# Sparse attention in a two-layer kernel: one more copy out of PSUM, transposes issued earlier, loads on another queue

## The chip, the cores and the metric

The program runs on one core of a Trainium2 chip. The metric is the time of one execution on the device in microseconds (us). PE is the tensor engine, DVE the vector engine, ACT the scalar engine, POOL the GpSimd engine and SP the sync engine, which here only issues transfers.

## The reference, cut to what matters

The whole network is a butterfly feed-forward layer, a state-space layer, the feed-forward layer again, a routed expert layer, an attention layer and the expert layer once more, on 2 x 2048 tokens of width 256. The change touches the attention layer alone:

```python
x = x + 0.5 * _L1_ffn_ref(_layernorm(x), ...)          # experts; their sum is added in the next stage
x = x + _L1_attn_ref(_layernorm(x), L1_attn_w_qkv, L1_attn_w_out)
# inside: 16 heads of 16, q, k, v = layernorm(x) @ w_qkv.T
mask = causal & (abs(row - col) <= 128 | col % 64 == 0)
attn = softmax(where(mask, q @ k.T * 16 ** -0.5, -inf))
out = (attn @ v) @ w_out.T
```

## The kernel before

Each engine has an instruction stream of its own, written out by hand as a function per block; the streams meet only at semaphores. A block (the fold, the layers, each half of the attention) ends when all engines have ended it, so blocks do not overlap. `attention` (L2475) calls two blocks.

**`qkv_block` (L1823)** goes over eight blocks of 512 tokens. For block i the vector engine adds the two expert results to x (`combine`, L1927, eight instructions on `got` and `x`), takes the statistics, normalises into `xn`; PE turns `xn` (L142); ACT and DVE split the turned activations into a high and a low part (L151, L102); PE multiplies (`project`, L1983: q, k, then v), with three products for each full one. ACT copies q whole and the high parts of q and k out of PSUM (`take_qk`, L1959), DVE the low parts (`lows`, L1914) and v (`take_v`). SP stores the high and low parts to `q_parts` and `k_parts` in DRAM, one transfer of 256 KB for each part and each half of the 256 features. q has the order high, low, high, so six transfers for q and four for k per block (`store`, L1873). `high` and `low` have two buffers; their reuse waits on `stored`. SP also issues the loads of x and of the two expert results (`load`, L1856, three transfers of 512 KB) and the store of x. All of these stand in SP's one stream, in this order for iteration i: load(i+2), store_x(i+1), store(i). `x` and `got` have three buffers.

**`attend_block` (L2013)** goes over 32 tiles of 128 queries. Each has four groups of four heads (`gr` 0 to 3), and the stages of neighbouring groups and tiles overlap. In group gr of tile t PE issues in this order:

- `scores` of the next group into `S_ps` (two buffers); in gr 3 these are `scores_strided(t+1)` (the sparse columns, `Ss_ps`) and then `scores(t+1, 0)`
- gr 0: `turn_O(t-2)`; gr 1: `turn_strided(t-1)`; gr 3: `flatten_O(t-1)`, which turns the unnormalised sums back; all of these write `T_ps[1]`
- `turn_P(.., 0)`: transposes of the probabilities of the previous group's first half into `T_ps[0]`
- `gather_V` of the group before that (probabilities times v into `O_ps`); in gr 1 also `gather_strided`
- `turn_P(.., 1)`: the second half into `T_ps[1]`
- gr 0: `project_out(t-2)` into `T_ps[0]`

DVE takes the row maxima (`maxima`, L2169), makes the shifts (L2177), shifts the strided scores (`shift_strided`, L2180, in gr 2, after `maxima(t, 3)` and before `take_PT0(t, 1)`), copies `T_ps[0]` out (`take_PT0`, L2189), copies the sums (`take_O`), normalises (`normalise`, L2200, in gr 3, straight out of `T_ps[1]`) and adds the residual (`output`). ACT does the exponentials (`exps`, L2263), copies `T_ps[1]` out (`take_PT1`, L2277, after the exponentials of the next group; `take_PTs`; `take_OT`, L2288) and copies the next queries. SP loads the windows of keys and queries for a tile by eight transfers (`load_qk`, L2100), four of 256 KB and four of 128 KB.

The waits that the steps below lean on: `turn_P(t, gr, 0)` waits until group gr-1 has been copied out of `T_ps[0]` (`PT0_taken`, L2351), `turn_O` waits for `on_ready` and for `PT1_taken` up to gr 2 of the tile before (L2405, L2406), `turn_P(.., 2, 1)` waits for `on_ready` (L2359).

Of the kernel before, what the change touches and what calls it, by code (L numbers as in the profile page):

```python
# [19 lines left out]
P = 128  # L20
# [1802 lines left out]
def qkv_block(nc, g, a, qkv, x_in, done_dram, x_out, q_parts, k_parts):  # L1823
# [5 lines left out]
    with ExitStack() as ctx:  # L1829
# [25 lines left out]
        def _(sp):  # L1855
            def load(i):  # L1856
                if i >= NB:
                    sp.wait_ge(x_stored[i % NB], 16 * (i // NB))
                    sp.wait_ge(s["ln"], LN_OPS * (i - NB + 1))
                sp.dma_start(x[i % NB][:], tiles(x_in, i)).then_inc(x_loaded[i % NB], 16)  # L1860
                for j in range(TOPK):
                    sp.dma_start(got[i % NB][:, j], tiles(done_dram, j * NBLK + i)).then_inc(fetched[i % NB], 16)

            load(0)
            for name, t in w.items():
                sp.dma_start(t[:], a[name].rearrange("(k p) n -> p k n", p=P)).then_inc(w_in, 16)
            load(1)
# [21 lines left out]
            for i in range(NBLK):  # L1889
                if i + 2 < NBLK:  # L1890
                    load(i + 2)
# [6 lines left out]
            for n in range(2):  # L1898
                for p in range(2):
                    sp.wait_ge(stored[n][p], 16 * NBLK // 2 * KD * (3 - n))  # L1900
# [12 lines left out]
        def _(dve):  # L1913
            def lows(i):  # L1914
                for m in range(2 * KD):
                    dve.wait_ge(qk_taken, 2 * KD * i + m + 1)
                    if i >= 2:
                        dve.wait_ge(stored[m // KD][i % 2], 16 * KD * (3 - m // KD) * (i // 2))
# [36 lines left out]
        def _(act):  # L1955
# [3 lines left out]
            def take_qk(i, b):  # L1959

                for m in range(2 * KD):
# [6 lines left out]
                    if i >= 2:  # L1968
                        act.wait_ge(stored[m // KD][i % 2], 16 * KD * (3 - m // KD) * (i // 2))
# [6 lines left out]
            for i in range(LAST):  # L1976
                take_qk(i, i // BPB)
# [35 lines left out]
def attend_block(nc, g, a, qkv, q_parts, k_parts, x_in, x_out):  # L2013
# [9 lines left out]
    with ExitStack() as ctx:  # L2023
# [26 lines left out]
        OU = r.sb("OU", [P, NGR, P])  # L2050
        on = r.sb("on", [P, D])
# [8 lines left out]
                 "PT1_taken PV_done O_ready O_taken O_flat rdens on_ready O_turned OT_taken out_ready o_ready xr_in "  # L2060
# [6 lines left out]
        QK_IN = 16 * 8  # L2067
# [25 lines left out]
        def _(sp):  # L2093
# [6 lines left out]
            def load_qk(t, p, b):  # L2100
                wait(sp, "S_ready", NGR * (t - 1))
                for o in range(2):
                    for half in range(2):
# [4 lines left out]
                        q3 = q_parts.rearrange("(j o r) t -> o r j t", o=2, r=3 * HD)[o]  # L2108
# [488 lines left out]
```

## Time and profile before

| | us |
|---|---|
| median of 3 runs | 3295.17 (3292.82 to 3295.32) |
| profiled execution | 3293.37 |
| its span | 3291.6 |
| `qkv_block`, from its first transfer to its end | 2010.3 to 2178.6 |
| `attend_block` | 2178.6 to about 2750.4 |

| engine | busy us | share of the span |
|---|---|---|
| PE | 2659.4 | 81% |
| DVE | 1921.7 | 58% |
| ACT | 1724.4 | 52% |
| POOL | 1366.4 | 42% |

Busy shares are means over stages of very different kinds. What the change touches lies within the 740 us of the two attention blocks, and has to be read from them. Times in the rows further down count from the start of the span.

### The profile page before, as it was taken

What the parts mean: (1) busy time and instruction counts of PE and PEld (TensorE: products, weight loads), DVE (VectorE), ACT (ScalarE), POOL (GpSimd) and SP (SyncE); (2) the same over time, 40 slices, a digit from 0 to 9 for tenths busy, and PEclk for the clock granted to TensorE, in tenths of its full rate; (3) what the DMA queues carried; (4) which work ended last, traced back from release to release, by engine and by line L of the source; (5) the groups of instructions that cost most, each with busy time, mean ns of one, the idle gap of its engine ahead of it and who ended that gap; (6) DMA issues with size and microseconds to landing.
All of it is one profiled execution on the core that took longest, in us unless ns stands there. A gap on an engine that the chain in (4) does not pass through costs nothing. (4 is left out here: it accounts for less than half of the span.)

```text
span 3291.6 us, 54380 instructions
## 1 busy us (share of the span) xinstructions
PE 2659.4 (81%) x20561; PEld 2182.1 (66%) x20624; DVE 1921.7 (58%) x3154; ACT 1724.4 (52%) x3178; POOL 1366.4 (42%) x744
## 2 busy tenths in 40 slices
PE   1797957888888886998499996748888887399993
PEld 1687825665666665797389995536666666389992
DVE  7653218888888897654533334636666665533334
ACT  1542428888998896542154542226555562254540
POOL 6110019889888895111267761000000001276750
PEclk7898978999999999997599998779999996599996
DMA  6112742233323331115323224765555556223316
GB/s 247 65 46 64 212 93 58 64 91 79 74 58 68 78 79 59 39 33 193 101 86 102 86 62 133 259 165 112 110 113 113 108 99 206 83 81 105 100 49 212
DMA packets 280768, 344.02 MB, mean 105 GB/s; under 512 B 29939, under 2 KB 222325, under 8 KB 277844
## 3 DMA queue, kind: packets, MB, share of 16 engines
q1 hardware_dynamic: 262484, 297.59, 33.8%
q0 software_dynamic: 12288, 31.60, 3.0%
q10 hardware_dynamic: 5760, 11.57, 0.9%
q8 instruction: 162, 2.65, 0.3%
q14 instruction: 74, 0.61, 0.1%
HBM read 234.37 MB, written 108.02 MB: 104 GB/s over the span
## 5 line engine op out<-in xcount | busy, mean ns | idle before, releaser
L933 POOL TENSOR_TENSOR mam_dBu<-mam_Bq,mam_dtu 128x1024 f32<-128x1024 f32 x256 | 603.0, 2387 | 36.2 <-DVE mam_h L1094 20.5
L1094 DVE TENSOR_TENSOR_SCAN mam_h<-mam_dA_ps,mam_h_last,mam_dBu 128x512 f32<-128x512 f32 x384 | 466.1, 1266 | 63.1 <-ACT mam_dA_ps L993 42.6
L1191 PE MATMUL mam_hT_ps<-g_ident,mam_h 128*128 128x128 f32 x2048 | 330.7, 297 | 73.2 <-ACT mam_hT L1006 70.2
L1191 PEld LDWEIGHTS mam_hT_ps<-g_ident,mam_h 128*128 128x128 f32 x2048 | 272.4, 196 | 163.0 <-ACT mam_hT L1006 116.9
L993 ACT ACTIVATE mam_dA_ps<-mam_dt,g_neg_A 128x512 f32<-128x512 f32 x512 | 364.8, 713 | 19.1 <-DVE mam_h L1094 17.8
L1713 ACT ACTIVATE expert_hid_high<-expert_h_ps,expert_b 128x512 fp32r<-128x512 f32 x256 | 176.1, 688 | 352.0 <-PE expert_h_ps L98 325.4
L1006 ACT COPY mam_hT<-mam_hT_ps 128x512 f32<-128x512 f32 x512 | 307.5, 601 | 62.5 <-PE mam_hT_ps L1191 62.0
L102 DVE TENSOR_TENSOR expert_hid_low<-expert_h_ps,expert_hid_high 128x512 fp32r<-128x512 f32 x256 | 177.1, 692 | 231.8 <-ACT expert_h_ps L1713 231.8
L1339 POOL TENSOR_TENSOR route_rstd<-route_mv,g_minus_half 128x4 f32<-128x4 f32 x16 | 19.4, 1214 | 678.0 <-DVE route_mv L1355 678.0
L2269 ACT ACTIVATE att_probs<-att_S_ps,att_shift 128x256 f32<-128x256 f32 x512 | 200.6, 475 | 190.9 <-DVE att_shift L2177 187.4
L96 PE MATMUL expert_y_ps<-expert_w_high,expert_hid_high 128*128 128x256 f32 x1024 | 285.9, 279 | 0.0
L97 PE MATMUL expert_y_ps<-expert_w_high,expert_hid_low 128*128 128x256 f32 x1024 | 283.5, 277 | 0.0
L98 PE MATMUL expert_y_ps<-expert_w_low,expert_hid_high 128*128 128x256 f32 x1024 | 283.3, 277 | 0.0
L1632 POOL DMA_INDIRECT done<-expert_y,g_send x128 | 127.5, 996 | 217.5 <-DVE expert_y L1746 203.2
L96 PE MATMUL expert_h_ps<-expert_xT_high,expert_w_high 128*128 128x512 f32 x512 | 201.9, 394 | 7.4 <-DVE expert_xT_low L102 7.4
L98 PE MATMUL expert_h_ps<-expert_xT_low,expert_w_high 128*128 128x512 f32 x512 | 203.4, 397 | 0.0
L97 PE MATMUL expert_h_ps<-expert_xT_high,expert_w_low 128*128 128x512 f32 x512 | 202.7, 396 | 0.0
L2173 DVE TENSOR_REDUCE att_top_w<-att_S_ps 128x4 f32<-128x1024 f32 x128 | 156.8, 1225 | 75.7 <-PE att_S_ps L2344 75.2
L1622 POOL DMA_INDIRECT expert_x<-rows,g_fetch x128 | 131.8, 1030 | 163.2 <-issue 95.9
L1746 DVE TENSOR_TENSOR expert_y<-expert_y_ps,expert_b 128x256 f32<-128x256 f32 x128 | 54.5, 426 | 239.9 <-PE expert_y_ps L98 239.9
L97 PEld LDWEIGHTS expert_y_ps<-expert_w_high,expert_hid_low 128*128 128x128 f32 x1024 | 192.6, 188 | 0.1
L98 PEld LDWEIGHTS expert_y_ps<-expert_w_low,expert_hid_high 128*128 128x128 f32 x1024 | 192.5, 188 | 0.0
(312 smaller groups left out, 6748.1 us busy)
## 6 DMA issues: line engine op xcount, KB each, us to landing
mam_Bq<-bc_T SPq DMA_DIRECT2D x32, 1024.0 KB, 12.9
att_Kw<-k_parts SPq DMA_DIRECT2D x128, 256.0 KB, 4.9
proj_T<-inp_o SPq DMA_DIRECT2D x16, 1024.0 KB, 6.1
done<-g_zeros SPq DMA_DIRECT2D x32, 512.0 KB, 7.7
expert_w<-in_fc_T_dram SPq DMA_DIRECT2D x16, 1024.0 KB, 5.1
expert_w<-in_fc_dram SPq DMA_DIRECT2D x16, 1024.0 KB, 5.7
att_qz<-q_parts SPq DMA_DIRECT2D x128, 128.0 KB, 5.5
mam_hs<-proj_T SPq DMA_DIRECT2D x8, 1030.0 KB, 6.1
```

The costliest lines, as they stand in the source:

```text
L96: nc.tensor.matmul(out, lhs[0], rhs[0], start=start, stop=False)
L97: nc.tensor.matmul(out, lhs[1], rhs[0], start=False, stop=False)
L98: return nc.tensor.matmul(out, lhs[0], rhs[1], start=False, stop=stop)
L102: return engine.tensor_tensor(low, x, high.bitcast(F32), ALU.subtract)
L933: nc.gpsimd.tensor_tensor(dBu[b // 2 % NB][:], Bq[q][:, m:m + 2, :], dtu[:, k:k + 1, :].to_broadcast([P, 2, BLK]), ALU.mult)\
L993: nc.scalar.activation(dA_ps[b % NA][:], dt[c % 2][:, k, :], ACT.Exp, scale=g["neg_A"][:, k, st:st + 1]).then_inc(s["dA_ready"], 1)
L1006: nc.scalar.copy(hT[e % NT_][:], hT_ps[e % NP][:]).then_inc(s["hT_taken"], 1)
L1094: nc.vector.tensor_tensor_scan(h[U % NH][:, m, :], dA_ps[b % NA][:], dBu[b // 2 % NB][:, m % 2, :], first, ALU.mult, ALU.add).then_inc(s[" ...
L1191: t = nc.tensor.transpose(hT_ps[e % NP][:, j * P:(j + 1) * P], flat[:, tile * QS + j::NTB], g["ident"][:])
L1713: nc.scalar.activation(h, h_ps[n % NHP][:], ACT.Relu, bias=b1[e % 2][:, m:m + 1], scale=1.0)\
L2173: nc.vector.tensor_reduce(top_w[:, h], S_ps[gr % 2][:], AX.X, ALU.max).then_inc(s["tops"], 1)
L2269: nc.scalar.activation(probs[gr][:, h, :], S_ps[gr % 2][:, h, :], ACT.Exp, bias=shift[:, hh:hh + 1], scale=0.25).then_inc(s["exp_done"], 1)
```

## The change

It has these parts, all in the two attention blocks.

1. In `qkv_block` the loads of x and of the expert results are issued by ACT: load(0) and load(1) at its start, load(i+2) at the head of iteration i, ahead of `take_qk(i)`. SP starts with the weights.
2. q is stored as high and low only: four transfers for q and four for k per block, so eight in place of ten; `q_parts` shrinks from 3D to 2D rows.
3. `load_qk` builds the order high, low, low, high from it on loading: for each half, one transfer of 32 rows and two of 16 in place of two of 32 (ten transfers per tile in place of eight, the same bytes).
4. A new ACT step `take_flat(t-1)` in gr 3, ahead of the exponentials, copies `T_ps[1]` (128x512) to a new SBUF tile `flat`; `normalise` reads `flat`. `turn_P(.., 2, 1)` waits for `flat_taken` in place of `on_ready`.
5. In gr 3 PE issues `turn_P(t, 2, 0)` first, ahead of `scores_strided` and `scores`.

```diff
         @block.sync
-            load(0)
             for name, t in w.items():
                 sp.dma_start(t[:], a[name].rearrange("(k p) n -> p k n", p=P)).then_inc(w_in, 16)
-            load(1)
...
-                for n, dram, pad, order in ((0, q_parts, 0, (high[i % 2], low[i % 2], high[i % 2])),
-                                            (1, k_parts, (b + 1) * P, (high[i % 2], low[i % 2]))):
+                for n, dram, pad in ((0, q_parts, 0), (1, k_parts, (b + 1) * P)):
                     sp.wait_ge(qk_low, 2 * KD * i + (n + 1) * KD)
-                    rows = dram.rearrange("(f h s d) t -> f s h d t", f=KD, s=len(order), d=HD)
+                    rows = dram.rearrange("(f h s d) t -> f s h d t", f=KD, s=2, d=HD)
                     for f in range(KD):
-                        for j, part in enumerate(order):
+                        for j, part in enumerate((high[i % 2], low[i % 2])):
...
             for i in range(NBLK):
-                if i + 2 < NBLK:
-                    load(i + 2)
...
         @block.scalar
+            def load(i):
+                if i >= NB:
+                    act.wait_ge(x_stored[i % NB], 16 * (i // NB))
+                    act.wait_ge(s["ln"], LN_OPS * (i - NB + 1))
+                act.dma_start(x[i % NB][:], tiles(x_in, i)).then_inc(x_loaded[i % NB], 16)
+                for j in range(TOPK):
+                    act.dma_start(got[i % NB][:, j], tiles(done_dram, j * NBLK + i)).then_inc(fetched[i % NB], 16)
+
+            load(0)
+            load(1)
             act.wait_ge(w_in, 16 * 3)
...
             for i in range(LAST):
+                if i + 2 < NBLK:
+                    load(i + 2)
                 take_qk(i, i // BPB)
                 take_xT(i + 1)
...
-                        q3 = q_parts.rearrange("(j o r) t -> o r j t", o=2, r=3 * HD)[o]
-                        sp.dma_start(qz[p][rows, :, o, :].bitcast(F32), q3[half * HD:half * HD + 2 * HD, :, bass.ds(t * P, P)])\
-                            .then_inc(qk_in[p], 16)
+                    q2 = q_parts.rearrange("(j o r) t -> o r j t", o=2, r=2 * HD)[o]
+                    for to, fr, n in ((0, 0, 2 * HD), (2 * HD, HD, HD), (3 * HD, 0, HD)):
+                        sp.dma_start(qz[p][o * 64 + to:o * 64 + to + n, :, o, :].bitcast(F32),
+                                     q2[fr:fr + n, :, bass.ds(t * P, P)]).then_inc(qk_in[p], 16)
...
             def normalise(t):
-                dve.wait_ge(s["O_flat"], t + 1)
+                dve.wait_ge(s["flat_taken"], t + 1)
                 wait(dve, "on_ready", t)
-                sums = T_ps[1][:].rearrange("p (h w) -> p h w", w=STRIP)
-                nc.vector.reciprocal(rden[:], sums[:, :, HD]).then_inc(s["rdens"], 1)
+                nc.vector.reciprocal(rden[:], flat[:, :, HD]).then_inc(s["rdens"], 1)
...
+            def take_flat(t):
+                act.wait_ge(s["O_flat"], t + 1)
+                wait(act, "on_ready", t)
+                nc.scalar.copy(flat[:].rearrange("p h w -> p (h w)"), T_ps[1][:]).then_inc(s["flat_taken"], 1)
...
+                    if gr == 3 and not is_first(t):
+                        take_flat(t - 1)
                     if gr < NGR - 1:
                         exps(t, gr + 1)
...
                     if gr == 2:
-                        wait(pe, "on_ready", t)
+                        wait(pe, "flat_taken", t)
...
             def turn_O(t, taken):
                 pe.wait_ge(s["on_ready"], t + 1)
+                pe.wait_ge(s["flat_taken"], t + 1)
...
                 for gr in range(NGR):
+                    if gr == 3:
+                        turn_P(t, 2, 0)
                     if gr < NGR - 1:
                         scores(t, p, b, half, gr + 1)
...
-                    if turned:
+                    if turned and gr != 3:
                         turn_P(turned[0], turned[2], 0)
```

## Rows read from the trace of the kernel before

**Rows 1.** The head of the profile's page.

```profile
span 3291.6 us, 54380 instructions
```

**Rows 2.** Busy time by window: start:end, us, engines, then PEclk, DMA share, GB/s.

```profile
2010.00:2178.00 168.00, 94.45 (x448) 78.54 (x448) 94.84 (x243) 38.12 (x83) 9.64 (x12) 0.74 0.66 233
2232.00:2740.00 508.00, 440.74 (x4332) 350.66 (x4391) 337.44 (x564) 295.77 (x712) 0.00 (x0) 0.99 0.53 103
```

**Rows 3.** Waits from 2060 to 2200: who waited for whom, total us, times, longest.

```profile
DVE qkv_x L1935 <- DMA qkv_got<-done: 27.0, 5, 5.6
```

**Rows 4.** Timeline of DVE in qkv_block: start, us, what, idle before and its releaser.

```profile
2031.83 3.44 DVE L1935 SCALAR_TENSOR_TENSOR qkv_x<-qkv_got,g_share,qkv_x 128x256 f32<-128x256 f32 x8
...
2045.12 3.44 DVE L1935 SCALAR_TENSOR_TENSOR qkv_x<-qkv_got,g_share,qkv_x 128x256 f32<-128x256 f32 x8
...
2062.69 3.45 DVE L1935 SCALAR_TENSOR_TENSOR qkv_x<-qkv_got,g_share,qkv_x 128x256 f32<-128x256 f32 x8 [4.71 <-DMA qkv_got<-done]
...
2136.42 3.46 DVE L1935 SCALAR_TENSOR_TENSOR qkv_x<-qkv_got,g_share,qkv_x 128x256 f32<-128x256 f32 x8 [5.59 <-DMA qkv_got<-done]
```

**Rows 5.** Timeline of SP's queue: first and last store of q and k.

```profile
2041.14 0.77 SPq L1881 DMA_DIRECT2D q_parts<-qkv_high  x1
...
2167.28 0.60 SPq L1881 DMA_DIRECT2D k_parts<-qkv_low  x1
```

**Rows 6.** Windows again: loads alone, then stores of q and k alone.

```profile
2019.00:2021.00 2.00, 0.00 (x0) 0.00 (x0) 1.89 (x6) 0.26 (x1) 0.00 (x0) 0.50 1.09 348
2164.00:2168.00 4.00, 0.00 (x0) 0.00 (x0) 0.00 (x0) 0.00 (x0) 0.00 (x0) 0.50 0.53 204
```

**Rows 7.** Transfers from 2060 to 2200: count, KB each, median us to landing.

```profile
q_parts<-qkv_high SPq DMA_DIRECT2D x27, 256.0 KB
qkv_got<-done SPq DMA_DIRECT2D x8, 512.0 KB, 9.8
```

**Rows 8.** Timeline of one period of attend_block, all engines; columns as in Rows 4.

```profile
2400.48 1.10 PE L2416 MATMUL att_T_ps<-att_wo_T,att_OT 128*128 128x256 f32 x4 [0.41 <-issue]
...
2408.59 0.68 DVE L2192 COPY att_PT<-att_T_ps 128x512 f32<-128x512 f32 x1
...
2408.82 0.37 PE L2325 MATMUL att_Ss_ps<-att_smask,att_ones 1*128 1x512 bf16 x1 [0.83 <-DVE att_str_in L2183]
...
2411.01 0.60 PE L2401 MATMUL att_T_ps<-g_ident,att_OU 128*128 128x128 f32 x4
...
2411.44 0.60 PE L2363 MATMUL att_T_ps<-g_ident,att_probs 128*128 128x128 f32 x4
...
2412.76 1.57 ACT L2269 ACTIVATE att_probs<-att_S_ps,att_shift 128x256 f32<-128x256 f32 x4 [2.22 <-DVE att_shift L2177]
...
2413.53 0.63 PE L2363 MATMUL att_T_ps<-g_ident,att_probs 128*128 128x128 f32 x4 [0.91 <-DVE att_on L2207]
...
2414.20 0.60 ACT L2280 COPY att_PT<-att_T_ps 128x512 f32<-128x512 f32 x1
...
2414.95 0.41 PE L2408 MATMUL att_T_ps<-g_ident,att_on 128*128 128x128 f32 x2
...
2416.76 0.69 DVE L2192 COPY att_PT<-att_T_ps 128x512 f32<-128x512 f32 x1
...
2417.52 0.73 PEld L2416 LDWEIGHTS att_T_ps<-att_wo_T,att_OT 128*128 128x128 f32 x4 [0.81 <-issue]
2417.55 1.10 PE L2416 MATMUL att_T_ps<-att_wo_T,att_OT 128*128 128x256 f32 x4 [0.60 <-issue]
```

**Rows 9.** Groups by line, 2232 to 2740: busy us, mean ns, idle before.

```profile
L2286 ACT COPY att_PTs<-att_T_ps 128x512 f32<-128x512 f32 x30 | 17.6, 586 | 24.8 <-PE att_T_ps L2385 24.8
```

**Rows 10.** Timeline of the first two tiles of attend_block.

```profile
2185.56 0.45 SPq L2109 DMA_DIRECT2D att_qz<-q_parts  x1
...
2207.28 0.80 PE L2344 MATMUL att_S_ps<-att_Kw,att_qz 128*128 128x256 f32 x2 [1.96 <-DMA att_qz<-q_parts]
```

More of the change, by code:

```diff
@@ L1855, in _ @@
         def _(sp):
[L1856 to L1862, printed above, removed]
-            load(0)
             for name, t in w.items():
                 sp.dma_start(t[:], a[name].rearrange("(k p) n -> p k n", p=P)).then_inc(w_in, 16)
-            load(1)
             for b in range(BATCH):
@@ L1899, in _ @@
                 for p in range(2):
-                    sp.wait_ge(stored[n][p], 16 * NBLK // 2 * KD * (3 - n))
+                    sp.wait_ge(stored[n][p], 16 * NBLK // 2 * KD * 2)
         @block.gpsimd
@@ L1917, in lows @@
                     if i >= 2:
-                        dve.wait_ge(stored[m // KD][i % 2], 16 * KD * (3 - m // KD) * (i // 2))
+                        dve.wait_ge(stored[m // KD][i % 2], 16 * KD * 2 * (i // 2))
                     low_part(nc.vector, low[i % 2][:, m, :], qk_ps[m][:], high[i % 2][:, m, :]).then_inc(qk_low, 1)
@@ L1968, in take_qk @@
                     if i >= 2:
-                        act.wait_ge(stored[m // KD][i % 2], 16 * KD * (3 - m // KD) * (i // 2))
+                        act.wait_ge(stored[m // KD][i % 2], 16 * KD * 2 * (i // 2))
                     nc.scalar.copy(high[i % 2][:, m, :], qk_ps[m][:]).then_inc(qk_taken, 1)
+            def load(i):
[7 more added lines that the diff above has]
+            load(1)
             act.wait_ge(w_in, 16 * 3)
@@ L2050, in attend_block @@
         OU = r.sb("OU", [P, NGR, P])
+        flat = r.sb("flat", [P, HEADS, STRIP])
         on = r.sb("on", [P, D])
@@ L2066, in attend_block @@
         N_IN = 7
-        QK_IN = 16 * 8
+        QK_IN = 16 * 10
         def wait(eng, name, value):
@@ L2200, in normalise @@
             def normalise(t):
-                dve.wait_ge(s["O_flat"], t + 1)
+                dve.wait_ge(s["flat_taken"], t + 1)
                 wait(dve, "on_ready", t)
-                sums = T_ps[1][:].rearrange("p (h w) -> p h w", w=STRIP)
-                nc.vector.reciprocal(rden[:], sums[:, :, HD]).then_inc(s["rdens"], 1)
+                nc.vector.reciprocal(rden[:], flat[:, :, HD]).then_inc(s["rdens"], 1)
                 dve.wait_ge(s["rdens"], t + 1)
                 wait(dve, "O_turned", t)
-                nc.vector.tensor_tensor(on[:].rearrange("p (h d) -> p h d", h=HEADS), sums[:, :, 0:HD],
+                nc.vector.tensor_tensor(on[:].rearrange("p (h d) -> p h d", h=HEADS), flat[:, :, 0:HD],
                                         rden[:].unsqueeze(2).to_broadcast([P, HEADS, HD]), ALU.mult)\
@@ L2317, in _ @@
             take_PTs(LAST)
+            take_flat(LAST)
             take_OT(LAST)
@@ L2480, in attention @@
                    v=r.sb("v", [P, BATCH * (QT + 1) * VROW + STRIP - VW]))
-        q_parts = nc.dram_tensor("q_parts", (3 * D, TOK), F32).ap()
+        q_parts = nc.dram_tensor("q_parts", (2 * D, TOK), F32).ap()
         k_parts = nc.dram_tensor("k_parts", (2 * D, BATCH * SPAD), F32).ap()
```

2 lines of the change are left out of this document (1 added, 1 removed).

## The prediction, made before the changed kernel was run

> **What bounds the kernel now.** I took the windows first, then for each attention block the waits and the timeline of the engine that never rests. The two blocks have different limits, so they are summed apart.
>
> In `qkv_block` no compute engine is near full (DVE 94.84 us of 168) while the transfer engines are 0.66 busy [rows 2]. The waits say where it shows: DVE waits five times for the expert results, 27.0 us in all [rows 3]. Two blocks go by without such a wait, 13.29 us apart (2045.12 - 2031.83); the later ones take (2136.42 - 2062.69) / 4 = 18.43 us [rows 4]. The tempting reading is that the loads stand behind the stores in SP's stream and that 27.0 us vanish with another queue. I do not take it, because of the transfer rates. Loads alone move 348 GB/s at a share of 1.09; the stores of q and k alone move 204 GB/s at a share of 0.53 [rows 6]. A share stuck at half while nothing else runs and SP still has stores in hand is what one sees if these stores run on eight of the sixteen transfer engines and fill those. In the code the destination is walked as 8 heads x 16 x 512. Then the eight engines have this work from the first store on: 80 stores of 256 KB [rows 7], 262144 B / 204 GB/s = 1.285 us each, 102.8 us; five loads of 1.57 MB at 348 GB/s, 4.52 us each, 22.6 us; six stores of x at 1.51 us, 9.0 us. The sum is 134.4 us. The block really takes from 2041.14 [rows 5] to its end at 2178.6, 137.5 us. So these engines are full all the way, and the late loads are a sign of that, not the cause.
>
> The Trainium skill (DMA: Bandwidth & Descriptors, rules for kernel authors) says that spreading transfers over the queues of several engines does not help bandwidth, since they run on the same 16 engines. By it the move of the queue is worth nothing where they are full and only the stores cut count, against 27.0 us by the reading from the waits; the agreement of 134.4 with 137.5 us above speaks for the rule here.
>
> In `attend_block` PE is busy 440.74 of 508 us at a clock of 0.99 [rows 2]. One period is 2417.55 - 2400.48 = 17.07 us [rows 8]. PE waits in three places in it: 0.83 us ahead of the strided scores for the shifted strided scores, 0.91 us ahead of the third group's second transposes for the normalisation, and 0.60 to 0.81 us ahead of the output projection [rows 8]. Between the projection and the strided scores PE has no wait for another engine; a shift at the projection therefore is a shift of the whole period.
>
> **The stores and the queue in `qkv_block`.** Two of ten stores go, in eight blocks: 16 x 1.285 = 20.6 us less work on the eight full engines. Is something else next? DVE's own chain is 13.29 us a block; the transfers need, after the change, 137.5 - 20.6 = 116.9 us from the first store, or 82.2 + 22.6 + 9.0 = 113.8 us by the sum, over 14 us for each of eight blocks. So the transfers stay the bound, and the full 20.6 us count. The loads issued by ACT: three DMA instructions per block, and the queue they pass is ACT's, where `take_qk(i)` and the copies of the turned activations stand behind them. ACT is busy 38.12 of 168 us [rows 2], so an instruction of 0.45 us on SP [rows 10] three times a block is covered; without that cover it would be 1.35 us a block. load(0) and load(1) now share the transfer engines with the weights and the zero rows that SP issues in parallel: 0.79 + 0.52 MB at 348 GB/s are 3.8 us if all of it goes ahead of load(0), and none if it goes behind. I take +1.0 us, for the weights were already in flight beside load(0). Block sum: -19.6 us, bounds -27.0 + 0 (the waits) and -20.6 / 2 + 3.8 = -6.5.
>
> **Ten transfers for eight in `load_qk`.** In the steady state SP has them issued long before use; the bytes are the same, and a window of 0.53 share [rows 2] has room: 0. In the first two tiles PE waits for them (1.96 us in the second) [rows 10]. Two more instructions of 0.45 us [rows 10] in each of the two loads, up to 1.8 us: I take +1.2, bounds 0 and 1.8.
>
> **The moved transposes and the new copy in `attend_block`.** Here is the step that decides the sign of this block. Take the tile of rows 8. `turn_P(t, 2, 0)` goes to the head of gr 3, where PE sat waiting anyway, but it has a wait of its own: `PT0_taken` of group 1. DVE does that copy after it has shifted the strided scores: 2408.59 + 0.68 = 2409.27 [rows 8]. PE answered such a copy 0.10 us after its end at the projection (2416.76 + 0.69 = 2417.45, then 2417.55), so it starts at 2409.37, not in the hole before 2408.82. Its four transposes hold PE for 2411.44 - 2411.01 = 0.43 us (the pitch of two such groups back to back). The strided scores start at 2409.80, 0.98 us later than 2408.82. Behind them on PE stand `scores(t+1, 0)` and `flatten_O`; behind those scores are DVE's maxima, its shift, ACT's exponentials and `take_PT1(t, 2)`.
>
> What is gained: the second transposes no longer wait for the normalisation but for ACT's copy. The turned-back sums start at 2411.01 + 0.98 = 2411.99 and end 0.60 later; the copy, of the same shape out of the same tile as an older one, is 0.586 us [rows 9], so `flat` is there at about 2413.23 and PE goes on at 2413.38 with the 0.15 us of the other answers. Against 2413.53 that is 0.15 us won: the late strided scores use up nearly all of the wait that goes. ACT is idle then (2.22 us ahead of its exponentials), so the copy itself delays nothing. DVE's normalisation keeps its price; I put no gain on reading SBUF.
>
> What is late next: the exponentials move from 2412.76 to 2413.74, and with them `take_PT1(t, 2)` behind them on ACT, from 2414.20 to 2415.18, ended at 2415.78. `turn_O` waits for that copy, so it goes from 2414.95 to 2415.93. It is +0.98 us where PE used to run straight through. Behind it stand `turn_P(.., 3, 0)`, `gather_V` and `turn_P(.., 3, 1)`, and then the projection, ahead of which PE had 0.81 us to spare (0.60 by the matmul row), since DVE's copy held it. Now the transposes that this copy needs are late, but their copy would end at about 2417.5, no later than PE is free. The projection is late by 0.98 - 0.81 = 0.17 us, or by 0.98 - 0.60 = 0.38 us. I take 0.20 us, near the weight-load row, as that engine's gaps are recorded and the matmuls' ends are modelled. The period is 17.27 us. Over 31 periods: +6.2 us, bounds +11.8 and, if the late copy turned out to hold nobody, 31 x -0.15 = -4.7.
>
> At the end of the block the last tile has nothing beside it: the copy adds its 0.6 us, the earlier transposes take 0.2 off: +0.4.
>
> **Sum**, against the profiled execution (span 3291.6 us [rows 1], time 3293.37, 1.8 below the median of the runs): -20.6 + 1.0 + 1.2 + 6.2 + 0.4 = -11.8 us. Profiled 3281.6, median 3283.4.
>
> **The rivals.** *No loss in the attention block.* The same as above, but the delayed copy of ACT holds nobody at `turn_O`, because the exponentials of the next tile are not late by the full 0.98 us. For it: PE's total work per tile is the same. Against it: the copy ended at 2414.80 and `turn_O` started at 2414.95, the very 0.15 us of an answer. 6.2 turns into -4.7: 3272.5.
>
> *Bytes bind, not eight engines.* If 204 GB/s were a limit of writing alone, loads on a queue of their own would run beside it, DVE's 13.29 us chain would be the bound, and the block would end about 32 us earlier (last combine near 2031.83 + 6 x 13.29 = 2111.6, then some 34 us for the last two blocks' stores, which took 42 us before). 3295.2 - 32 + 8.8 = 3272. Against it stands the share of 0.53.
>
> *Loads still late.* ACT has to wait for `stored` inside `take_qk` before it comes to the next load. If that makes each of the five loads leave the full engines idle for 2 us, 10 of the 20.6 us go: 3293.4. For it: ACT's stream has these waits; against: two blocks of stores are then still queued.
>
> *Slower: the 0.98 us goes through whole.* If the projection's spare time is not spare, because DVE's copy of the fourth group's first half (2416.76) comes as much later as the transposes it waits for, each period grows by 0.98 us: 31 x 0.98 = 30.4 in place of 6.2, 3283.4 + 24.2 = 3307.6. It is slower than before as soon as the period grows by more than (19.6 - 1.6) / 31 = 0.58 us. For it: copy, transposes and `turn_O` are one chain; against it: that copy was held by DVE's maxima and shift, not by the transposes.
>
> **How the numbers follow.** Forecast 0.48, no loss 0.15, bytes bind 0.12, loads late 0.13, slower 0.12. The forecast's own range, by the bounds of its small terms (start 0 to 3.8, first tiles 0 to 1.8, period 0.0 to 0.38), is 3275 to 3292. The range that holds 8 in 10 takes in the two faster rivals and the late loads: 3268 to 3298; the slower case stays out. A measurement of this kernel tells about 0.2%, 6.6 us: faster is below 3288.6 (0.43 + 0.15 + 0.12), within lies 0.05 of the forecast and most of the late loads, slower is the last rival and a little of the others.
>
> **What would show it.** Right: `qkv_block` ends some 20 us earlier with the last window still at 204 GB/s and half share; DVE's waits for the expert results smaller or gone, but waits for stored parts in their place on ACT or DVE; SP's stream never empty. In `attend_block` the wait ahead of the strided scores gone from there and about 1.4 us ahead of the third group's first transposes, by DVE's L2192; `turn_O` now waiting for ACT; a period of 17.2 to 17.4 us. Wrong: a period below 17.07, or the store window at more than 204 GB/s.

## The result, and the profile after

| | before | after |
|---|---|---|
| median of the comparison's runs, us | 3293.73 (3289.27 to 3298.67) | 3301.64 (3293.16 to 3307.76) |
| span of the profiled execution | 3291.6 | 3306.0 |
| `qkv_block` | 168.3 | 159.4 |
| `attend_block` | 571.7 | 589.3 |

The ratio is 1.0024, 95% interval 1.0015 to 1.0032: slower by a quarter of a per cent, and outside the predicted range of 3268 to 3298. The two blocks give -8.9 + 17.6 = +8.7 us, close to the 7.9 us of the medians. The profiled execution of the changed kernel is the slowest of its fourteen (3307.8 us), and 4.9 us of its longer span lie ahead of the two blocks (the first transfer stands at 2015.2 in place of 2010.3), in stages that the change does not touch. So the question has two halves: where 11 of 20 us went in the first block, and why the second lost 18 where 8 were expected.

The windows of the changed kernel; columns are those of [rows 2].

```profile
2016.00:2174.00 158.00, 88.55 (x448) 74.90 (x448) 94.42 (x243) 37.74 (x83) 8.90 (x12) 0.76 0.66 221
2232.00:2740.00 508.00, 433.87 (x4258) 342.76 (x4247) 329.44 (x552) 304.16 (x724) 0.00 (x0) 0.99 0.58 103
```

Read against [rows 2]: in `qkv_block` the share of the transfer engines is still 0.66 although a fifth of the stores is gone, and the rate fell from 233 to 221 GB/s. In `attend_block` PE has less busy time in the same 508 us (433.87 for 440.74), that is, it gets through less.

**`qkv_block`.** The waits from 2060 to 2200 of the changed kernel (who, for whom, total us, times, longest), which answer to [rows 3]:

```profile
ACT qkv_high L1957 <- DMA k_parts<-qkv_low: 19.9, 5, 6.3
DVE qkv_low L102 <- ACT qkv_high L1957: 18.1, 6, 4.8
...
ACT qkv_high L1957 <- DMA q_parts<-qkv_low: 4.2, 3, 1.8
...
DVE qkv_x L1922 <- DMA qkv_got<-done: 2.3, 1, 2.3
```

The 27.0 us of [rows 3] are nearly gone, and 24.1 us of ACT's waits for landed stores stand in their place, with DVE behind ACT. Its first and last combines, and SP's first store and the next block's first transfer:

```profile
2025.15 3.45 DVE L1922 SCALAR_TENSOR_TENSOR qkv_x<-qkv_got,g_share,qkv_x 128x256 f32<-128x256 f32 x8 [15.62 <-DMA qkv_got<-done]
...
2125.73 3.44 DVE L1922 SCALAR_TENSOR_TENSOR qkv_x<-qkv_got,g_share,qkv_x 128x256 f32<-128x256 f32 x8
```

```profile
2047.69 0.77 SPq L1870 DMA_DIRECT2D q_parts<-qkv_high  x1
...
2174.61 0.36 SPq L2098 DMA_DIRECT2D att_hmask<-in_hmask_dram  x1
```

The first combine comes 9.91 us after the block's first transfer (2015.24), against 8.28 before. From the first store to the end are 126.9 us, where the prediction said 116.9.

**`attend_block`.** One period of the changed kernel in the order of time, columns as in [rows 8]:

```profile
2403.93 1.03 PE L2425 MATMUL att_T_ps<-att_wo_T,att_OT 128*128 128x256 f32 x4
...
2411.96 0.68 DVE L2193 COPY att_PT<-att_T_ps 128x512 f32<-128x512 f32 x1
...
2412.79 0.63 PE L2371 MATMUL att_T_ps<-g_ident,att_probs 128*128 128x128 f32 x4 [1.43 <-DVE att_PT L2193]
...
2413.35 0.39 PE L2333 MATMUL att_Ss_ps<-att_smask,att_ones 1*128 1x512 bf16 x1
...
2416.20 0.59 ACT L2291 COPY att_flat<-att_T_ps 128x512 f32<-128x512 f32 x1 [2.27 <-PE att_T_ps L2409]
...
2416.93 0.63 PE L2371 MATMUL att_T_ps<-g_ident,att_probs 128*128 128x128 f32 x4 [0.19 <-ACT att_flat L2291]
...
2419.50 0.41 PE L2417 MATMUL att_T_ps<-g_ident,att_on 128*128 128x128 f32 x2 [1.03 <-ACT att_PT L2280]
...
2421.34 1.03 PE L2425 MATMUL att_T_ps<-att_wo_T,att_OT 128*128 128x256 f32 x4
```

From projection to projection this period is 2421.34 - 2403.93 = 17.41 us. Each link of the predicted chain is there up to `turn_O`: the moved transposes wait for DVE's copy, the strided scores come 0.56 us behind them, the wait ahead of the second transposes has shrunk from 0.91 to 0.19 us, and `turn_O` has a new wait of 1.03 us for ACT. The projection no longer waits at all. Over the steady part (2232 to 2740) the two waits that are new are of one size in all 29 tiles:

```profile
PE att_T_ps L2371 <- DVE att_PT L2193: 41.3, 29, 1.4
...
PE att_T_ps L2417 <- ACT att_PT L2280: 27.9, 29, 1.0
```

From one output of a tile to the next, 29 periods take 17.540 us in the mean against 16.940 before. Most are 17.4, and four are 18.3 to 18.5. In those PE runs at the lower level of its clock. The windows around one of them:

```profile
2300.00:2307.00 7.00, 5.83 (x69) 4.76 (x67) 5.35 (x9) 3.84 (x10) 0.00 (x0) 1.00 0.32 90
2307.00:2312.00 5.00, 4.74 (x23) 3.44 (x25) 1.76 (x4) 1.39 (x4) 0.00 (x0) 0.70 1.18 186
```

The granted clock (the first of the last three columns, 1.00 being full speed) falls from 1.00 to 0.70 in the mean of the stretch that follows PE's wait of 1.43 us for DVE's copy. The loads that start in the same stretch (transfer share 1.18) are not what sets it apart: one tile earlier the wait is again 1.43 us, the share 1.19, and the clock stays at 1.00.

```profile
2289.80:2294.80 5.00, 4.75 (x42) 3.65 (x42) 2.69 (x6) 2.21 (x6) 0.00 (x0) 1.00 1.19 185
```

Two matmuls of the same form on PE's timeline, ahead of the wait and behind it:

```profile
2303.65 0.59 PE L2352 MATMUL att_S_ps<-att_Kw,att_qz 128*128 128x256 f32 x2
...
2309.31 0.99 PE L2352 MATMUL att_S_ps<-att_Kw,att_qz 128*128 128x256 f32 x2
```

### The profile page after: what moved, and what is told of

It reads as the page before. It is cut to its first block and busy times, and to the rows that moved or that the text cites. A ratio compares the mean times of both kernels' runs of the same rounds, so it can differ in the third digit from the quotient of the medians.

```text
span 3306.0 us, 54606 instructions
## 1 busy us (share of the span) xinstructions
PE 2663.6 (81%) x20624; PEld 2181.5 (66%) x20624; DVE 1922.4 (58%) x3154; ACT 1743.4 (53%) x3210; POOL 1367.2 (41%) x744
## 5 line engine op out<-in xcount | busy, mean ns | idle before, releaser
L993 ACT ACTIVATE mam_dA_ps<-mam_dt,g_neg_A 128x512 f32<-128x512 f32 x512 | 364.9, 713 | 19.3 <-DVE mam_h L1094 17.9
L2371 PE MATMUL att_T_ps<-g_ident,att_probs 128*128 128x128 f32 x1024 | 158.9, 278 | 51.0 <-DVE att_PT L2193 45.6
## 6 DMA issues: line engine op xcount, KB each, us to landing
mam_Bq<-bc_T SPq DMA_DIRECT2D x32, 1024.0 KB, 13.1
```

What stands on the lines that cost most here:

```text
L993: nc.scalar.activation(dA_ps[b % NA][:], dt[c % 2][:, k, :], ACT.Exp, scale=g["neg_A"][:, k, st:st + 1]).then_inc(s["dA_ready"], 1)
L2371: m = nc.tensor.transpose(T_ps[c][:, h * P:(h + 1) * P], probs[gr][:, h, c * P:(c + 1) * P], g["ident"][:])
```

## The experiments

All times of blocks below are from one profiled execution of each kernel, by SP's first transfers of each block; the same code of `qkv_block` gave 159.4, 155.1 and 155.9 us in three kernels, a spread of 4.3 us, so smaller differences between two single executions are not read. "Period" is the mean of 29. "Whole" is a median of fourteen executions for the kernel before and the changed kernel, of four for e1, e5 and e6, and a single execution for the other experiments.

| kernel | `qkv_block` | of it from first store | `attend_block` | period | whole, us |
|---|---|---|---|---|---|
| before | 168.3 | 137.5 | 571.7 | 16.940 | 3293.7 |
| after | 159.4 | 126.9 | 589.3 | 17.540 | 3301.6 |
| e1_no_move | 155.1 | 122.8 | 550.5 | 16.226 | 3262.8 |
| e2_move_only | 167.4 | 136.9 | 622.9 | 18.612 | 3346.7 |
| e3_loads_on_sp | 146.3 | 116.5 | 591.1 | 17.596 | 3295.3 |
| e4_queue_only | 185.9 | 153.5 | 569.9 | 16.939 | 3312.0 |
| e5_wide_stores | 126.9 | 96.3 | 559.1 | 16.226 | 3242.0 |
| e6_best_parts | 147.6 | 117.3 | 550.0 | 16.223 | 3257.5 |
| e7_copy_first | 155.9 | 123.3 | 562.2 | 16.723 | 3273.6 |
| e8_later_loads | 154.6 | 122.0 | 552.1 | 16.222 | 3262.1 |
| e9_wide_act | 128.5 | 95.8 | 560.6 | 16.233 | 3251.2 |
| e10_three_buffers | 154.1 | 121.8 | 552.5 | 16.260 | 3262.3 |
| e11_three_sp | 147.6 | 117.0 | 551.6 | 16.260 | 3259.5 |

The kernel before, run beside them, had medians of 3295.3 (e1 to e4), 3294.0 (e5 to e8) and 3294.7 (e9 to e11).

### e1_no_move: the change without the moved transposes

The edit, against the changed kernel:

```diff
                 for gr in range(NGR):
-                    if gr == 3:
-                        turn_P(t, 2, 0)
...
-                    if turned and gr != 3:
+                    if turned:
                         turn_P(turned[0], turned[2], 0)
```

> The changed kernel with its fifth part undone: the third group's first transposes stand again behind the scores; copy, stores and queue stay. Theory A (the moved transposes wait for DVE's copy of group 1 and push everything behind them, and the copy of the sums is itself a gain): the mean period of attend_block, 17.53 us in the changed kernel over 29 periods and 16.94 before, falls to about 16.2, since the wait for the normalisation goes and nothing is late; attend_block takes about 550 us against 589.3 and 571.8; the whole is 20 to 35 us faster than before. Theory B (ACT's extra copy is what costs): the period stays at 17.2 or more and the block at 580 or more. qkv_block as in the changed kernel, about 159 us.

Measured: 3262.82 us, ratio to before 0.9904 (0.9885 to 0.9924). The period falls to 16.226 us, below the one of before. PE in one period of this kernel:

```profile
2395.52 0.37 PE L2333 MATMUL att_Ss_ps<-att_smask,att_ones 1*128 1x512 bf16 x1 [0.83 <-DVE att_str_in L2184]
...
2397.70 0.60 PE L2409 MATMUL att_T_ps<-g_ident,att_OU 128*128 128x128 f32 x4
2398.14 0.60 PE L2371 MATMUL att_T_ps<-g_ident,att_probs 128*128 128x128 f32 x4
2398.67 0.65 PE L2383 MATMUL att_O_ps<-att_PT,qkv_out_v 128*32 128x128 f32 x16
2399.24 0.65 PE L2371 MATMUL att_T_ps<-g_ident,att_probs 128*128 128x128 f32 x4
...
2401.64 0.41 PE L2417 MATMUL att_T_ps<-g_ident,att_on 128*128 128x128 f32 x2 [0.83 <-ACT att_PT L2280]
```

Where PE waited 0.91 us for the normalisation [rows 8] it now runs straight on: the copy of 0.58 us ends beside the transposes and the product that lie between the turned-back sums and their successor. The copy, with the wait moved onto it, is thus worth 0.71 us a period, 21 us in the block, and it is the moved transposes that undo it.

### e2_move_only: the kernel before with the moved transposes alone

```diff
                 for gr in range(NGR):
+                    if gr == 3:
+                        turn_P(t, 2, 0)
...
-                    if turned:
+                    if turned and gr != 3:
                         turn_P(turned[0], turned[2], 0)
```

> The kernel before with the moved transposes alone (PE issues turn_P(t, 2, 0) at the head of gr 3), no copy, old stores and queue. Theory A: the strided scores come about 1.15 us later and, as the second transposes still wait for the normalisation, so does all behind them; mean period 17.9 to 18.2 against 16.94, attend_block about 600 us or more. Theory B: the move costs little, period 17.0 to 17.2 and block 572 to 580. qkv_block 168 us by both.

Measured: 3346.72 us, 51.4 above the before of that call, all of it in `attend_block` (+51.2). PE of this kernel:

```profile
2412.09 0.63 PE L2363 MATMUL att_T_ps<-g_ident,att_probs 128*128 128x128 f32 x4 [1.42 <-DVE att_PT L2192]
...
2414.20 0.99 PE L2344 MATMUL att_S_ps<-att_Kw,att_qz 128*128 128x256 f32 x2
...
2418.43 0.63 PE L2363 MATMUL att_T_ps<-g_ident,att_probs 128*128 128x128 f32 x4 [0.82 <-DVE att_on L2207]
```

The period of 18.61 us is above the 17.9 to 18.2 expected. The wait for the normalisation stays (0.82 us here, 1.34 in the next tile), now on top of the 1.42 us for the copy, and the scores run at the lower clock behind the latter. Alone the move costs 1.67 us a period; beside the copy 17.540 - 16.226 = 1.31. The two parts were not to be summed with one price for the move.

### e3_loads_on_sp: the change with the loads back in SP's stream

```diff
         @block.sync
+            load(0)
             for name, t in w.items():
...
+            load(1)
...
             for i in range(NBLK):
+                if i + 2 < NBLK:
+                    load(i + 2)
                 if i < LAST:
                     store_x(i + 1)
```

The same calls are gone from ACT's stream.

> The changed kernel with the loads of qkv_block back on SP's queue, the stores cut to eight. Theory A (work on the transfer engines alone counts, the queue is neutral): qkv_block 159 us as in the changed kernel. Theory B (two queues cost, ACT's waits for stored parts and interleaved loads leave the eight engines idle or slower; the prediction's 20.6 us were right for the stores): about 148 us. Theory C (the queue is what gave the gain): 165 us or more. attend_block as in the changed kernel, 589 us.

Measured: `qkv_block` 146.3 us, 13.1 shorter than with ACT's queue, and 116.5 us from the first store to the end, where the prediction had worked out 116.9 for the removed stores. `attend_block` is that of the change (591.1). The windows of this kernel, when only stores are left:

```profile
2153.00:2158.00 5.00, 0.00 (x0) 0.00 (x0) 0.00 (x0) 0.00 (x0) 0.00 (x0) 0.66 0.53 204
2158.00:2161.70 3.70, 0.00 (x0) 0.00 (x0) 0.00 (x0) 0.00 (x0) 0.00 (x0) 0.50 0.34 131
```

The store term was right: 116.5 us here, 117.3 and 117.0 in the two other kernels with eight stores and SP's queue (e6, e11). The queue's term was not. How large it is depends on the executions compared: 13.1 us between these two blocks, 6.3 us between the whole times (3301.6 as a median of fourteen, 3295.3 as one).

### e4_queue_only: the kernel before with the loads on ACT's queue

The edit is part 1 of the change, as the diff of the change shows it, by itself.

> The kernel before with the loads of qkv_block on ACT's queue alone, ten stores per block. Theory A (queue neutral): qkv_block 168 to 170 us, the 1.6 us being the start. Theory B (the second queue costs about 10 us): 178 us. Theory C (the queue gives): 160 us or less. attend_block 572 us by all.

Measured: `qkv_block` 185.9 us, 17.6 longer than before, where the expectation that the queue costs had 178; 3312.0 us for the whole, 16.7 above before. Its waits from 2060 to 2160:

```profile
ACT qkv_high L1958 <- DMA q_parts<-qkv_high: 22.8, 4, 7.2
ACT qkv_high L1958 <- DMA k_parts<-qkv_low: 20.8, 5, 5.0
DVE qkv_x L1923 <- DMA qkv_got<-done: 2.8, 2, 2.3
```

The waits for the loads all but vanish, as one would have hoped from [rows 3], and the block gets longer. The wait was exchanged for another; the work for the transfer engines stayed the same, and it took longer (the rate over the block is 210 GB/s for the 233 of [rows 2]).

### e8_later_loads: e1 with ACT's load issued behind `take_qk`

```diff
             for i in range(LAST):
-                if i + 2 < NBLK:
-                    load(i + 2)
                 take_qk(i, i // BPB)
+                if i + 2 < NBLK:
+                    load(i + 2)
```

> e1_no_move with ACT issuing load(i+2) behind take_qk(i) in place of ahead of it, so some 7 us later, on the same second queue. Theory A (loads that are early crowd the stores out and the waits for stored parts follow): qkv_block nearer to the 146.3 us of e3, 150 or less. Theory B (two queues at once cost, whenever the loads start): 155 to 160 as in e1 and the changed kernel.

Measured: 154.6 us for the block against 155.1. When ACT issues the loads makes no difference that can be read.

### e10_three_buffers and e11_three_sp: a third buffer for the parts that are stored

```diff
-        high, low = ([r.sb(f"{n}{b}", [P, 2 * KD, BLK], F32R) for b in range(2)] for n in ("high", "low"))
-        stored = [[r.sem(f"{n}{b}_stored") for b in range(2)] for n in ("q", "k")]
+        high, low = ([r.sb(f"{n}{b}", [P, 2 * KD, BLK], F32R) for b in range(3)] for n in ("high", "low"))
+        stored = [[r.sem(f"{n}{b}_stored") for b in range(3)] for n in ("q", "k")]
```

with every `i % 2`, `i // 2` of these changed to 3; e10 on top of e1 (loads on ACT), e11 on top of e6 (loads on SP).

> e1_no_move (loads on ACT's queue, eight stores) with three buffers for the high and low parts in place of two, so that ACT and DVE wait for a landed store one block later. If the price of ACT's queue comes from this: stores and loads share the engines, a store lands later, ACT's copy waits for it, and the next stores are late, so that the full engines run dry at times, then the slack of a third buffer removes it: qkv_block 155.1 to about 148 us, of which some 2 us of late start stay. If the full engines are simply less efficient with two queues (92 ns for a packet in place of 86), a third buffer changes nothing: 154 to 157 us.

> The same third buffer with the loads on SP's queue (e6_best_parts plus the buffer). By my theory of full engines nothing is left to win here: 147.6 us for qkv_block, at most 1 us less. If waits for buffers did leave holes there too, it would be 3 us or more shorter.

Measured: 154.1 and 147.6 us. ACT's waits for landed stores are gone from e10's trace, and the block is 1.0 us shorter than e1's, within the scatter; 7 us less had been expected if the waits were the cause. So in e1, where these waits are 14.2 us, they are not what costs. In the changed kernel, where they are 24.1 us, this was not tried. What the end of the block looks like in e10, nothing else running:

```profile
2154.00:2162.00 8.00, 0.00 (x0) 0.00 (x0) 0.00 (x0) 0.00 (x0) 0.00 (x0) 0.50 0.53 202
2162.00:2168.20 6.20, 0.00 (x0) 0.00 (x0) 0.00 (x0) 0.00 (x0) 0.00 (x0) 0.50 0.15 57
```

and in the changed kernel:

```profile
2162.00:2170.00 8.00, 0.00 (x0) 0.00 (x0) 0.00 (x0) 0.00 (x0) 0.00 (x0) 0.50 0.52 200
2170.00:2174.50 4.50, 0.00 (x0) 0.00 (x0) 0.00 (x0) 0.00 (x0) 0.00 (x0) 0.50 0.14 54
```

With ACT's queue in use the last 4.5 to 6.2 us run at a share of 0.14 or 0.15: I read it as a few of the eight engines still having stores while the others have finished. Counted as time at the full 0.53 that is 6.2 x (1 - 0.15 / 0.53) = 4.4 us lost in e10 and 3.3 in the changed kernel. With the loads on SP's queue it is 3.7 x (1 - 0.34 / 0.53) = 1.3 us in e3. Unequal progress of the eight engines would give this; the views show only the mean of all engines, so it is not shown.

A larger part of the changed kernel's loss lies earlier, in stretches in which the stores of q and k travel alone and SP has more of them in hand. Two such stretches of the changed kernel, and one of e3:

```profile
2130.00:2140.00 10.00, 8.27 (x49) 7.22 (x48) 7.50 (x20) 3.46 (x8) 1.01 (x1) 0.93 0.48 139
2145.00:2155.00 10.00, 3.38 (x27) 3.09 (x25) 3.24 (x6) 1.53 (x5) 0.00 (x0) 0.85 0.48 141
```

```profile
2135.00:2155.00 20.00, 12.42 (x68) 10.49 (x66) 9.89 (x17) 4.53 (x10) 0.00 (x0) 0.91 0.53 200
```

The share is nearly the same, 0.48 for 0.53, but the rate is 139 and 141 GB/s for 200: the eight engines are not idle, each packet takes longer. Against the 204 GB/s of [rows 6] the two stretches lose 10 x (1 - 139 / 204) + 10 x (1 - 141 / 204) = 6.3 us. With the 3.3 - 1.3 = 2.0 us of the end that is some 8 of the 10.4 us between 126.9 and 116.5. In both stretches every packet is of SP's queue, so the slow packets are not being mixed with loads at that moment. The other kernels with ACT's queue have such stretches too (156 GB/s at 0.49 from 2145 to 2155 of e1, 145 at 0.48 from 2148 to 2158 of e4). Why the packets are slow stays open.

### e9_wide_act: wide stores (e5, below) with the loads on ACT's queue

The edit is part 1 of the change on top of e5.

> As e5_wide_stores (128 rows per store), but with the loads of x and of the expert results on ACT's queue again. Three theories of why that queue cost 7.5 us with eight narrow stores (155.1 against 147.6 us for qkv_block) and 17.6 us with ten (185.9 against 168.3). (A) Two queues share the eight transfer engines badly that the narrow stores fill: with wide stores there are no such engines, and the block stays at e5's 126.9 us, but for the start, where ACT's queue lost about 2 us: 126.9 to 129.5. (B) ACT's stream itself is the price, its waits ahead of each load and the copies behind them: 7 to 17 us again, 134 to 144. (C) Only the start costs, and the rest in the other runs was the scatter of one execution: 129, and e10 would show no gain.

Measured: 128.5 us, and 95.8 from the first store against e5's 96.3. The first combine comes 10.1 us after the block's first transfer against 8.05. So with wide stores what is left of the price of ACT's queue is the start, some 2 us. This rules out theory B, that ACT's stream itself is the price. It fits theory A, two queues on eight full engines, but it does not show that two queues cost nothing on sixteen: here DVE's chain binds (next experiment), and a small loss on the transfer engines would be hidden behind it. Theory C, that the rest was scatter, expected the same 129 us and no gain in e10, and both came. What speaks against it is the time behind the first store: with eight narrow stores it is 121.8 to 126.9 us in the five kernels with ACT's queue (the change, e1, e7, e8, e10) and 116.5 to 117.3 in the three with SP's (e3, e6, e11).

By subtraction from e6, ACT's queue costs 155.1 - 147.6 = 7.5 us in e1, 2.1 at the start and 5.4 behind the first store; the medians of the whole times of these two, four executions each, differ by 5.3 us.

### e5_wide_stores and e6_best_parts: stores over 128 rows, and the good parts together

e6 is the change without the moved transposes and with the loads on SP. e5 is e6 with another layout in DRAM: all high rows, then all low rows, so that a store walks 128 rows in place of 8 x 16; a tile's loads become sixteen of 16 rows.

```diff
-                    rows = dram.rearrange("(f h s d) t -> f s h d t", f=KD, s=2, d=HD)
+                    rows = dram.rearrange("(s f c) t -> f s c t", f=KD, s=2)
...
-                            sp.dma_start(rows[f, j][:, :, bass.ds(i * BLK + pad, BLK)], part[:, n * KD + f, :].bitcast(F32))\
+                            sp.dma_start(rows[f, j][:, bass.ds(i * BLK + pad, BLK)], part[:, n * KD + f, :].bitcast(F32))\
...
+                kk, qq = (v.rearrange("(s j o d) t -> s o d j t", s=2, o=2, d=HD) for v in (k_parts, q_parts))
+                    for n, (sk, sq) in enumerate(((0, 0), (1, 1), (0, 1), (1, 0))):
```

> The two parts that paid put together: the changed kernel with the moved transposes undone and the loads back on SP's queue. qkv_block 146 us as in e3 and attend_block 550 us as in e1: the whole 9 to 13 us faster than e1_no_move, about 3252, or 0.987 of before. If the two parts met somewhere, the sum of the blocks would not be 697.

> As e6 (no moved transposes, loads on SP's queue), but q_parts and k_parts hold all high rows and then all low rows, so that a store's destination is 128 rows in one piece in place of 8 x 16; a tile then takes sixteen loads of 16 rows. Theory A (an 8 x 16 destination confines a store to eight transfer engines): a window with nothing but these stores moves over 300 GB/s at a share near 1 in place of 204 at 0.53, and DVE's 13.3 us per block bind: qkv_block 127 to 135 us against 146.3. Theory B (204 GB/s is a limit of writing to memory): rate, share and block as in e3, 146 us. attend_block as in e6 within 5 us.

Measured: e6 3257.54 us, ratio 0.9884 (0.9867 to 0.99), some 5 us above the 3252 expected, though the two blocks add up to the 697 us of the expectation (697.6). e5 3241.97 us, ratio 0.984 (0.9823 to 0.9856), the best of all. Its windows in `qkv_block`, the first of them a stretch in which only stores are left, the second most of the block:

```profile
2133.00:2139.00 6.00, 3.32 (x27) 3.03 (x25) 2.60 (x4) 0.66 (x2) 0.00 (x0) 1.00 0.93 350
...
2050.00:2130.00 80.00, 65.13 (x338) 55.23 (x338) 66.89 (x175) 27.38 (x61) 6.04 (x6) 0.88 0.87 295
```

Stores alone now move 350 GB/s at a share of 0.93, against 204 at 0.53 [rows 6], and the combines come 12.8 us apart for most blocks:

```profile
2073.75 3.44 DVE L1934 SCALAR_TENSOR_TENSOR qkv_x<-qkv_got,g_share,qkv_x 128x256 f32<-128x256 f32 x8
2086.53 3.44 DVE L1934 SCALAR_TENSOR_TENSOR qkv_x<-qkv_got,g_share,qkv_x 128x256 f32<-128x256 f32 x8
2099.30 3.44 DVE L1934 SCALAR_TENSOR_TENSOR qkv_x<-qkv_got,g_share,qkv_x 128x256 f32<-128x256 f32 x8
```

No combine waits for a load any more. I read the 12.8 us as DVE's own chain, near the 13.29 us of [rows 4]; the transfers bind no more. This confirms the prediction's reading that eight full engines bound the block, and it refutes the rival that writing alone had a limit of 204 GB/s. The Trainium skill (DMA: Bandwidth & Descriptors, "Why a DMA increments its semaphore by 16 and not by 1") says that a transfer is spread over the largest number of engines, at most 16, that divides the slowest dimension of both its sides: eight here for the 8 x 16 x 512 walk and sixteen for 128 rows. The two shares agree.

e5 gives back 9.1 us in `attend_block` (559.1 for 550.0), more than the 5 us allowed by the expectation, while its period is the same. Most of it is the start: the first output projection comes 61.8 us into the block for 53.5. PE waits in the first two tiles for loads that are now sixteen small ones, where e6 waited 5.12 and 3.00 us:

```profile
2158.44 0.61 PE L2344 MATMUL att_S_ps<-att_wmask,att_identb 128*128 128x512 bf16 x1 [7.75 <-DMA att_qz<-q_parts]
...
2178.17 0.61 PE L2344 MATMUL att_S_ps<-att_wmask,att_identb 128*128 128x512 bf16 x1 [7.30 <-DMA att_qz<-q_parts]
```

### e7_copy_first: the change with DVE's copy ahead of the shifted strided scores

```diff
                     if gr == 2:
+                        take_PT0(t, 1)
                         shift_strided(t)
...
-                    if gr:
+                    if gr == 2:
+                        pass
+                    elif gr:
                         take_PT0(t, gr - 1)
```

> The changed kernel with DVE's take_PT0(t, 1) ahead of shift_strided(t) in gr 2. Theory A (the moved transposes wait for that copy): they start 0.6 us earlier, the strided scores wait for the shift alone again and come about 0.54 us earlier, the spells of slow clock at that wait get rarer; mean period 16.8 to 17.0 against 17.54. Theory B (something else holds the period): 17.4 or more.

Measured: period 16.723 us, 0.82 shorter than the change's. PE of this kernel:

```profile
2411.43 0.63 PE L2374 MATMUL att_T_ps<-g_ident,att_probs 128*128 128x128 f32 x4 [0.73 <-DVE att_PT L2193]
2412.03 0.37 PE L2336 MATMUL att_Ss_ps<-att_smask,att_ones 1*128 1x512 bf16 x1
...
2418.15 0.41 PE L2420 MATMUL att_T_ps<-g_ident,att_on 128*128 128x128 f32 x2 [1.02 <-ACT att_PT L2283]
```

The period is a little below the 16.8 to 17.0 expected. The wait ahead of the moved transposes is halved, and about its 0.70 us come off the period (16.72 for the 17.41 of the change's ordinary tiles). No tile has the slower clock here: the periods with a wait of 0.73 us keep a granted clock of 1.00 over 2232 to 2700. So DVE's copy is the gate, as predicted. Even so the moved transposes cost 0.50 us against leaving them where they were (16.226).

## Why the prediction was wrong, step by step

**What bounds `qkv_block`: right.** Eight full engines, shown by e5; and the worth of the removed stores, 137.5 - 20.6 = 116.9 us, came out at 116.5 to 117.3 in the three kernels that keep SP's queue (e3, e11, e6).

**"Cover" for the moved queue: wrong, and half of the miss.** The prediction costed part 1 at ACT's issue time, hidden, plus 1.0 us at the start, and leaned on a rule of the Trainium skill that another issuing engine brings no bandwidth. Nothing was won by the move in any pair of kernels, as the rule has it. But "no gain" was taken for "no loss": beyond the start the term stood at nothing. Measured by blocks, the move costs 13.1 us in the change (e3), 7.5 in e1 against e6, 17.6 with ten stores (e4); by whole times it is 6.3, 5.3 and 16.7. The start was 1.5 to 2.7 us, not 1.0. The prediction's -19.6 became -8.9. Its own bound for this block, -6.5, would have held that, but both stated ranges were built without this bound. The rival "loads still late" had put 10 us on ACT's waits for landed stores; the size is right and those waits are there, but e10 takes them away in e1 and gains 1.0 us, within the scatter. The same page of the Trainium skill ("Issuing engines are not separate DMA queues") says that transfers of several issuers run on the same sixteen engines and interleave. That the interleaving is what costs here is not shown: the slow stretches from 2130 to 2155 (139 and 141 GB/s) hold packets of SP's queue alone. What failed is the price of nothing behind the start, and why the queue has a price stays open. What the runs do show is a lower rate of the stores and an uneven end in the kernels with ACT's queue.

**Period of `attend_block`: the chain right, its size off by three, the clock left out.** Three things make 0.60 out of 0.20 us. First, the period taken as base was 17.07 us, but in the trace of before two kinds alternate; PE's projections of that kernel:

```profile
2366.53 1.10 PE L2416 MATMUL att_T_ps<-att_wo_T,att_OT 128*128 128x256 f32 x4 [0.41 <-issue]
...
2383.60 1.10 PE L2416 MATMUL att_T_ps<-att_wo_T,att_OT 128*128 128x256 f32 x4 [0.59 <-issue]
...
2434.43 1.10 PE L2416 MATMUL att_T_ps<-att_wo_T,att_OT 128*128 128x256 f32 x4 [0.41 <-issue]
```

2383.60 - 2366.53 = 17.07, then 16.88 to 2400.48. The spare time of 0.60 or 0.81 us that was set against the delay belongs to the one kind, and the other has 0.41: the mean over 29 periods is 16.94 and not 17.07. Second, the delay from the projection to the strided scores was 1.08 us (2413.35 - 2403.93 = 9.42, against 2408.82 - 2400.48 = 8.34) and not 0.98: PE answered DVE's copy after 0.15 us and was held 0.56 us by the transposes, not 0.10 and 0.43; the copy itself ended 0.08 us sooner after the projection (8.71 for 8.79 us). By `turn_O` the delay is 1.10 us, and 0.76 us come back at the projection (1.84 for 2.60 us from `turn_O`), so the ordinary period grows by 0.34, from 17.07 to 17.41. That is within the 0.38 that the prediction allowed; against the true mean of 16.94 it is +0.47. Third, the four slow tiles add about 1 us each, 0.13 us a period in the mean (17.54 for 17.41); the wait of 1.4 us had been predicted, the slower clock that followed it in these four had not. 0.47 + 0.13 is the 0.60 measured, 17.4 us over the block for 6.2.

**The copy was undervalued.** The prediction saw that the late strided scores would use up the wait that goes, which is what the trace shows, and so wrote down 0.15 us. It did not go on to ask what the copy would bring without the move: 0.71 us a period. That is as large a gain as the one from the fewer stores (168.3 - 146.3 = 22.0 us of `qkv_block` in e3).

**First tiles and tail.** The first output comes 55.33 us into the block for 53.37 (+2.0, with ten transfers a tile; predicted +1.2, bound 1.8), and the part behind the last period is 25.32 for 27.10 us (-1.8, predicted +0.4). With the 17.4 us of the periods that makes the 17.6 of the block.

**The sum.** -19.6 fell short by 10.7 and +7.8 by 9.8 us; 3283.4 + 20.5 = 3303.9, for 3301.6 measured. The slower rival stated the point at which it decides as a period longer by 0.58 us. The period grew by 0.60, but the kernel would be no slower by that alone: with the loads on SP (e3) it is at 3295.3, the level of before. This rival also comes nearest in time, 3307.6, but by luck: its mechanism, that the projection has nothing to spare, is not what happened (0.76 of the 1.10 us came back), and it has no loss from the queue.

## What to carry to other kernels

Where a wait names late loads, look at the share of the transfer engines in a stretch with one kind of transfer: at half share with work in hand the layout of the destination is the thing to change (20.7 us of `qkv_block` here, of which 9.1 came back in the block that reads the new layout), and moving the loads to another engine's queue can cost a good part of what fewer stores win (7.5 to 13 of 21 us here). Before transposes or other work are moved into a hole ahead of a wait, find the semaphore of the moved work itself and what its producer does first; then take each part of a bundle alone, as one part (here the copy, 21 us) can be eaten by another. Take the base of a period over several periods, since kinds may alternate.

## What was not expected of the hardware

- Loads on a second queue beside stores that fill eight transfer engines lengthened a block by 7.5 to 17.6 us with the same bytes. In the changed kernel about half of it is slower stores, 139 and 141 GB/s at a share of 0.48 where SP's queue alone gave 200 at 0.53, in stretches with no load in flight; some is an uneven end (share 0.14 where 0.52 was held before). With wide stores the time behind the first store was the same with either queue (95.8 for 96.3 us), but there DVE bound the block. Why the packets are slower and the end uneven stays open.
- A wait of 1.43 us on PE was at times followed by some 5 us with a granted clock of 0.70 in the mean; in e7, with waits of 0.73 to 1.02 us, the clock stayed at 1.00. What decides in which tiles it happens stays open: the wait is the same in all 29, the drop came in four.
